# A transformer block on eight cores: GpSimd adds the two rotary products, and the first head's projection runs one step later

## What was changed

The sum of the two products is written by GpSimd, for all 16 heads, and VectorE takes the statistics of a block in the step after it, so that it does not wait for GpSimd within the same step. Before it writes the products of a block, VectorE waits until the sum of the block two before it is done, as T1 and T2 have two buffers each. GpSimd waits for the norm of the head before, as that reads QR. In the beginning the projection of a block comes one step later: TensorE projects block k-3 in front of the transposes of block k-1, where it projected block k-2; the rotary part and the copy of the values move by one step with it. The load of head 1's weights is issued after GpSimd's seventh sum.

```diff
--- before.py
+++ after.py
@@ -412,10 +412,10 @@
 
 
             w.wait_ge(d_id, 16)
-            for k in range(MC + 2):
-                if k >= 2:
+            for k in range(MC + 3):
+                if k >= 3:
                     for b in range(4):
-                        project(0, k - 2, b)
+                        project(0, k - 3, b)
                 m = k - 1
                 if 0 <= m < MC:
                     w.wait_ge(lnc, m + 1)
@@ -539,6 +539,7 @@
             def rope(h, m):
                 n, b = h * 16 + m, m % 2
                 w.wait_ge(pq, n + 1)
+                w.wait_ge(qr, n - 1)
                 v.tensor_tensor(T1[b][:], PQ[b][:, 0:256],
                                 AP(CS, m * 128, [[2 * MC * 128, 128], [0, 2], [1, 128]]),
                                 AOT.mult).then_inc(t1s, 1)
@@ -547,11 +548,11 @@
                                 AP(CS, (MC + m) * 128,
                                    [[2 * MC * 128, 128], [0, 2], [1, 128]]),
                                 AOT.mult).then_inc(t2s, 1)
-                w.wait_ge(t1s, n + 1)
-                w.wait_ge(t2s, n + 1)
-                v.tensor_tensor(QR[:, m * 256:(m + 1) * 256], T1[b][:], T2[b][:],
-                                AOT.add).then_inc(qr, 1)
-                w.wait_ge(qr, n + 1)
+                if m > 0:
+                    row_stats(h, m - 1)
+
+            def row_stats(h, m):
+                w.wait_ge(qr, h * 16 + m + 1)
                 w.wait_ge(hst, 7 * h)
                 for k in range(2):
                     col = 2 * m + k
@@ -568,7 +569,7 @@
                                 AOT.mult).then_inc(xnm, 1)
 
 
-            for k in range(MC + 3):
+            for k in range(MC + 4):
                 if k < MC:
                     w.wait_ge(d_x[k % 5], 16 * (k // 5 + 1))
                     w.wait_ge(xag, k)
@@ -583,11 +584,11 @@
                     v.bn_aggr(XM[k % 2][:, 0:2], XST[:]).then_inc(xag, 1)
                 if k == 0:
                     factors(0)
-                if k == 3:
+                if k == 4:
                     w.wait_ge(d_ct, 16)
                     w.wait_ge(d_st, 16)
-                if k >= 3:
-                    rope(0, k - 3)
+                if k >= 4:
+                    rope(0, k - 4)
             w.wait_ge(ones, 4)
             w.wait_ge(xtr, 32)
             v.memset(AP(LNC, 128, [[2 * E, 128], [129, 16], [1, 1]]), 1.0).then_inc(ones, 1)
@@ -599,8 +600,7 @@
                 if kind == "qkv" and bb == 3:
                     rope(h, a)
                 elif kind == "stats":
-
-
+                    row_stats(h, MC - 1)
                     w.wait_ge(qst, 32 * (h + 1))
                     me, ve, mo, vo = (AP(QST, k, [[192, 128], [6, 32]]) for k in (1, 2, 4, 5))
                     v.tensor_tensor(SMA[:], me, mo, AOT.add).then_inc(hst, 1)
@@ -779,8 +779,8 @@
                     w.wait_ge(xag, k + 1)
                     s.activation(xm[:, 2:3], xm[:, 1:2], ACTF.Sqrt,
                                  bias=cp(C_EPS)).then_inc(xsd, 1)
-                if k >= 3:
-                    values(0, k - 3)
+                if k >= 4:
+                    values(0, k - 4)
             for kind, h, a, bb in steps():
                 if kind == "qkv" and bb == 3:
                     values(h, a)
@@ -836,10 +836,26 @@
                         allow_slow_non_contiguous=True).then_inc(d_gam, 16)
             g.dma_start(out=BET[:], in_=AP(bet, 0, [[1, 128], [1, 1]]),
                         allow_slow_non_contiguous=True).then_inc(d_bet, 16)
-            w.wait_ge(lnc, 11)
-            wload(1)
+
+            def rotated(h, m):
+                n, b = h * 16 + m, m % 2
+                w.wait_ge(t1s, n + 1)
+                w.wait_ge(t2s, n + 1)
+                w.wait_ge(qn, 32 * (h - 1) + 2 * (m + 1))
+                g.tensor_tensor(QR[:, m * 256:(m + 1) * 256], T1[b][:], T2[b][:],
+                                AOT.add).then_inc(qr, 1)
+
+            for m in range(MC - 1):
+                rotated(0, m)
+                if m == 6:
+                    w.wait_ge(lnc, 11)
+                    wload(1)
             for kind, h, a, b in steps():
-                if kind == "wload":
+                if kind == "qkv" and b == 1 and a > 0:
+                    rotated(h, a - 1)
+                elif kind == "stats":
+                    rotated(h, MC - 1)
+                elif kind == "wload":
                     wload(h)
                 elif kind == "s" and b - 4 * a >= 0:
                     u = unit(h, a, b)
```

## The computation

```python
def apply_rope(x, cos, sin):
    x1, x2 = jnp.split(x, 2, axis=-1)
    return jnp.concatenate([x1 * c - x2 * s, x1 * s + x2 * c], axis=-1)

def attn(x):                       # x is already layer-normed over its columns
    q, k, v = jnp.split(x @ w_qkv, 3, axis=-1)      # 16 heads of 128
    q, k = apply_rope(q, cos, sin), apply_rope(k, cos, sin)
    q = layernorm(q, ln_scale, ln_bias)             # over the 128 of a head
    k = layernorm(k, ln_scale, ln_bias)
    a = jnp.tril(jnp.einsum('bhnd,bhmd->bhnm', q, k) ** 4)
    out = jnp.einsum('bhnm,bhmd->bhnd', a / a.sum(-1, keepdims=True), v)
    return out @ w_out

x = x + _layernorm(attn(_layernorm(x)))
bw = where(weight >= 0, 1, -1) * mean(abs(weight), axis=1)
x = x + _layernorm(_layernorm(x) @ bw.T + bias)
```

## Where the time went without the edit

| what | value |
|---|---|
| time, median of 3 runs | 1531.39 us (1529.48 to 1531.73) |
| the profiled execution's own time | 1532.59 us |
| its span on the slowest core | 1531.0 us (the cores: 1523.0 to 1531.0) |
| busy: TensorE / VectorE / ScalarE / GpSimd | 1401.3 / 1175.2 / 789.2 / 182.7 us |
| 60 to 90 us: TensorE / VectorE / ScalarE busy of 30 us | 20.12 / 25.02 / 22.62 us |
| 200 to 1100 us: TensorE / VectorE / ScalarE / GpSimd busy of 900 us | 846.82 / 709.64 / 642.20 / 150.01 us |
| VectorE's add of the products (L552) | 256 times, 435 ns each |

### Its profile

One profiled execution on the slowest core, in us unless ns is written; L12 is line 12 of the kernel. 1 busy time (PEld: TensorE's weight loads), 2 busy tenths in 40 slices (PEclk: granted clock), 3 DMA queues, 4 the chain that ended last, 5 costly groups with the idle time before them and its releaser, 6 DMA issues.

```text
span 1531.0 us, 31502 instructions; the slowest of 8 cores (1523.0 to 1531.0 us)
## 1 busy us (share of the span) xinstructions
PE 1401.3 (92%) x9121; PEld 811.3 (53%) x9256; DVE 1175.2 (77%) x3196; ACT 789.2 (52%) x1642; POOL 182.7 (12%) x374
## 2 busy tenths in 40 slices
PE   3669999999999999999999999867999999999996
PEld 1445566666666665566666666544434444444442
DVE  4868888888888878887888888765567777677777
ACT  3770567777777777777777677677000100101001
POOL 1000111211211102102111112212100000000000
PEclk9999999999999999999999999968999999999998
DMA  9544515624525545345236237956734243332222
GB/s 244 211 97 69 91 38 82 102 52 83 99 56 84 83 64 91 65 72 101 54 67 118 50 70 118 149 95 147 243 100 137 83 141 107 111 131 90 97 56 82
DMA packets 181734, 154.14 MB, mean 101 GB/s; under 512 B 164384, under 2 KB 164384, under 8 KB 173376
## 3 DMA queue, kind: packets, MB, share of 16 engines
q0 software_dynamic: 15840, 89.73, 25.8%
q1 hardware_dynamic: 165728, 62.40, 19.2%
HBM read 132.19 MB, written 29.36 MB: 106 GB/s over the span
## 4 chain that ended last, share of the span: by engine, by line
PE 56%; DVE 23%; issue 9%; DMA 7%; ACT 3%; SPq 1%; DVEq 1%; ACTq 0%; POOL 0%; another core or an unknown queue 0%; POOLq 0%
PE P L405 24%; PE P L497 13%; PE P L511 12%; PE P L456 4%; DVE QN L625 3%; DMA KFM<-QN 3%; PE P L439 3%; DVE T L542 2%; DVE QR L552 2%; DVE QST L559 2%; DMA AFM<-xb 2%; DVE T L545 2%; DVE OUTH L656 2%; DMA L2F<-LN2C 1%; ACT LNXT L767 1%
## 5 line engine op out<-in xcount | busy, mean ns | idle before, releaser
L405 PE MATMUL P<-WH,LNXT 128*128 128x384 bf16 x4096 | 759.8, 327 | 57.8 <-ACT LNXT L767 25.3
L405 PEld LDWEIGHTS P<-WH,LNXT 128*128 128x128 bf16 x4096 | 394.7, 98 | 312.7 <-issue 67.5
L797 ACT ACTIVATE XB<-P 128x512 bf16<-128x512 f32 (+3 forms) x640 | 329.8, 520 | 13.6 <-PE P L439 11.2
L802 ACT ACTIVATE S4B<-XB 128x512 bf16<-128x512 bf16 (+3 forms) x379 | 219.5, 579 | 54.6 <-ACT XB L797 1.3
L511 PE MATMUL P<-SW,L2F 128*128 128x512 fp8e4 x1024 | 225.0, 381 | 3.4 <-DMA L2F<-LN2C 3.4
L497 PE MATMUL P<-LNXT,WH 128*128 128x512 bf16 x994 | 219.6, 379 | 1.7
L439 PE MATMUL P<-QFM,KFM 128*128 128x512 bf16 (+3 forms) x535 | 185.8, 354 | 3.3 <-ACT XB L797 2.7
L511 PEld LDWEIGHTS P<-SW,L2F 128*128 128x128 bf16 x1024 | 100.6, 98 | 125.6 <-issue 6.1
L497 PEld LDWEIGHTS P<-LNXT,WH 128*128 128x128 bf16 x1024 | 100.0, 98 | 120.9 <-issue 0.2
L848 POOL TENSOR_TENSOR S4B<-S4B,TRI 128x128 bf16<-128x128 bf16 x160 | 76.2, 477 | 701.1 <-ACT S4B L802 698.4
L542 DVE TENSOR_TENSOR T<-P,CS 128x256 f32<-128x256 f32 x256 | 107.0, 418 | 64.7 <-PE P L405 64.1
(11 more groups left out here) (100 smaller groups left out, 1091.0 us busy)
## 6 DMA issues: line engine op xcount, KB each, us to landing
WH<-wqkv POOLq DMA_DIRECT2D x16, 1536.0 KB, 14.7
X<-xb POOLq DMA_DIRECT2D x9, 1024.0 KB, 5.1
out<-X POOLq DMA_DIRECT2D x9, 1024.0 KB, 4.6
XB<-fwt POOLq DMA_DIRECT2D x16, 512.0 KB, 8.9
LNXT<-wout POOLq DMA_DIRECT2D x16, 512.0 KB, 13.0
attn_sc<-AFM SPq DMA_DIRECT2D x15, 512.0 KB, 17.2
XB<-xb SPq DMA_DIRECT2D x7, 1024.0 KB, 7.5
WH<-attn_sc POOLq DMA_DIRECT2D x13, 512.0 KB, 5.9
```

The costliest lines, as they stand in the source:

```text
L405: mm = t.matmul(PQ[m % 2][:, 0:384], LNXT[:, m * E + kc * 128:m * E + (kc + 1) * 128], WH[par][:, kc * 384:(kc + 1) * 384], start=(kc == 0 ...
L797: s.activation(S2B[u % 4][:, 0:nj], PS[u % 4][:, 0:nj], ACTF.Square).then_inc(s2, 1)
L802: s.activation(S4B[u % 8][:, 0:nj], S2B[u % 4][:, 0:nj], ACTF.Square).then_inc(s4, 1)
```

## Measured

New time over old: 1.0039, so close to no change.

The changed kernel takes 1536.45 us (median of 7 runs) beside 1531.39 us for the kernel before: a ratio of 1.0039 with a 95% interval from 1.0025 to 1.0054. It is slower by 0.4%, where 1523 us was forecast.

What follows compares the result with a forecast made beforehand. ScalarE was to bind the beginning, TensorE the steps. A net gain of 8.8 us there and 1 us of small waits, against 1 to 2 us of delayed triangle products, gave 1523.0 us, range 1515 to 1531.

Steps and rivals of the forecast that it cites:

- The beginning: From 40 to 113 us, projection leaves the closed chain; ScalarE then binds, step 5.49 to 4.77 us, net gain 8.8 us.
- from the end of the normalisation to the transposes: In a step of the beginning, the gap between ScalarE's normalisation and the transposes, put at about 0.15 us of 4.77.
- The step that failed: From 200 to 1100 us TensorE binds, busy 847 of 900 us; VectorE loses about 15 adds a head, hardly on the path.
- small waits: From 200 to 1100 us, the gain expected back from taking the adds off VectorE: 1 us.
- late triangle products: GpSimd's adds stand in front of its triangle products and can only delay them; cost put at 1 to 2 us.
- GpSimd's room: GpSimd was said to have room for the adds, some 240 us over 1,000.
- The adds' length: One GpSimd add of 256 columns, estimated at 0.95 us from the triangle product's 477 ns for 128 columns.
- the strong way to the other side: Half of about 256 diagonal products, late behind adds, hold TensorE 0.1 us each: 13 us more, 1536 us; slower: chance 0.12.

## Review

### Why the prediction was wrong

**The main cause.** At the end of each head, the statistics of its last block, the factors, the first norms and then the emptying of the attention's PSUM banks hang on one sum. GpSimd starts that sum 1.5 us after its inputs are ready in an ordinary head (390.94 + 0.41 = 391.35 against 392.87 us), as it stands behind another sum and triangle products in GpSimd's list, 4.4 us for head 15, behind the issues of five loads, and it takes 726 ns instead of 435 (means of all blocks). With that one add of sixteen given back to VectorE the kernel takes 1515.3 us instead of 1536.4. TensorE's wait for the banks, 3.2 us in the kernel before and 10.6 in the changed one, is then 4.7 us, and the distance of the last two heads 60.7 us instead of 65.9. These two make up about 11 of the 21 us; TensorE's lower granted clock in short stretches is a further part (6.8 us at 0.50 on the slowest core, an estimated 3.4 us of work, against 3.4 us at 0.50, an estimated 1.7 us, with the add given back), and the rest was not traced. With all sums left on GpSimd and only this one moved forward in its list the kernel takes 1523.5 us, so its place in the list is the larger part of the cause.

**The beginning: right.** The forecast was that the projection leaves the closed chain of copy, projection and transposes, and that a step falls from 5.49 to 4.77 us, 8.8 us net. It fell to 4.87 us, and the stretch up to head 0's statistics from 118.6 to 109.4 us, 9.3 us. One term was too small: from the end of the normalisation to the transposes, 0.15 us, for which the forecast had no row, is 0.26 us (64.93 to 65.19). With the later projection alone the kernel took 1521.5 us, and the steps took as long as before.

**The step that failed.** The forecast said that TensorE binds in the steps, that VectorE's adds are hardly on its path, and that taking them away costs 1 us of small waits and 1 to 2 us of late triangle products. It was read from averages (TensorE busy 847 of 900 us, VectorE 710). The add of most blocks is indeed off the path. That of the last block of a head is on it, and that one was moved behind other work. The prediction priced GpSimd's room, never the place of the sum in its list, nor who waits for it at a head's end. In place of these 2 to 3 us the move of the adds cost 23 us, 21 of them by that one sum.

**The statistics one step later: not priced.** VectorE no longer waits 27 us between its own add and the statistics that read it. With this reordering and VectorE's adds the kernel took 1513.4 us, 8 us less than with the later projection alone. That the vanished idle time is the reason is argued, not shown; 29 us of extra VectorE work cost 5 us, which is of the same order. The change holds this gain, and the slower result hides it.

**The adds' length.** 0.95 us was estimated from the triangle product's columns; it is 0.73 us.

**Late triangle products: a wrong mechanism beside a right number.** They were priced at 1 to 2 us, and the strong way to the other side was 1536 us by triangle products that come late. The measured 1536.45 us agrees with that by luck. TensorE's wait for one kind of triangle product fell from 7.1 to 2.6 us. What came late was the sum behind the triangle products, not they behind it.

**Contention was left out**, and mattered little to this result: with the norm still at 406 ns, and the sign operation at 765, the kernel took 1515.3 us. It matters when VectorE keeps its own work: with adds on GpSimd that nobody reads, beside VectorE's own, the kernel went from 1513.4 to 1529.7 us. About 5 us of that answer to VectorE's added busy time (a run with 29 us of extra VectorE work took 1518.4 us) and some 3 us to the added instructions; where the other 8 us arise was not isolated, though TensorE's wait for the attention's banks rose from 3.2 to 7.4 us there.

### What to carry to other kernels

Before work is moved to an idle engine, find the one instance in the loop whose result ends a chain, and read what stands ahead of it in the new engine's list, issues of loads too; keep that instance on the fast engine if need be. A change of several parts should be timed part by part: two parts here gained 18 us together, and the third lost 23. An engine's own wait between a write and the read of it may be worth other work in between (8 us here), even where the engine's average says it has slack.

### What the runs showed of the hardware

VectorE operations became longer beside a GpSimd add, but not all. In the changed kernel the sign operation (bf16 to fp8, SBUF to SBUF) takes 0.41 us when GpSimd is still and 0.91 us when it starts just after a sum:

```profile
366.44 0.41 DVE L667 TENSOR_SCALAR XB<-XB 128x512 fp8e4<-128x512 bf16 x1
...
370.24 0.72 POOL L845 TENSOR_TENSOR QR<-T 128x256 f32<-128x256 f32 x1 [0.77 <-DVE T L546]
...
370.34 0.91 DVE L667 TENSOR_SCALAR XB<-XB 128x512 fp8e4<-128x512 bf16 x1
```

GpSimd's sum ends at 370.96 us and the sign operation at 371.25, as if its work had begun when the sum was near its end. VectorE's own add, with two inputs in SBUF, took 0.74 us beside a sum, and 0.71 us beside a triangle product in the kernel before; its mean there was 0.43 us. The products that read PSUM (413 to 421 ns) and the statistics (279 to 285 ns) kept their length in every run. The Trainium skill (SBUF — State Buffer, "Who interferes with whom" and "SBUF: two separate sides") says that VectorE's second port pair is shared with GpSimd under an exclusive lock, taken by VectorE operations in a two-port mode or, against a GpSimd operation that reads SBUF, with two SBUF inputs, and held for the whole instruction. The trace agrees in the kinds of operation that grew and did not grow, and in the 0.91 us.

The issues of loads take a compute operation's place on GpSimd: five issues ran 2.70 us in front of the last sum, about 0.54 us each.
